# Moving the split operands of TensorE to other places modulo 512 bytes in SBUF

## The chip, the cores and the metric

The kernel runs on the 8 cores of one Trainium2 chip in a single launch, with no traffic between the cores. Its time is the device time of the slowest core in microseconds (us). The time before is 194.27 us, the median of three runs (194.15 to 194.69).

## The reference, cut to what matters

The input is 4 sequences of 512 tokens with 128 numbers each. Six residual blocks follow each other:

```
x = x + 0.5 * ffn0(norm(x))      # 8 experts, top 2, silu(x Wg) * (x Wu), then Wd; 176 hidden each
x = x + scan(norm(x))            # gated linear attention, a scan along the 512 tokens
x = x + 0.5 * ffn0(norm(x))
x = x + 0.5 * ffn1(norm(x))      # 8 experts, top 2, silu(x W1 + b1), then W2 + b2; 512 hidden each
x = x + spikes(norm(x))          # attention with spiking neurons
x = x + 0.5 * ffn1(norm(x))
```

The two feed-forward networks (FFN) hold most of the arithmetic. "First layer" below means ffn0 and "second layer" ffn1.

## The kernel before

Two cores share one sequence. Each core keeps all 512 tokens up to the attention and computes the last FFN for its own 256 only. A sequence is cut into two chunks ("halves") of 256 tokens (W = 256), so the FFNs come as calls: up0/down0 with instances 0 to 3 (two calls of ffn0 for each chunk) and up1/down1 with instances 0 to 2. Every engine has a written order of its steps (TENSOR_ORDER and so on), and semaphores alone tie the engines together. From the second call of ffn0 on, the expert products have to be more exact than one pass in the fast format fp32r gives. So both operands are split into a high part, rounded to fp32r, and a low part, which is the rest, and each product is made of three matmuls (`mm3`):

```
mm(dst, l_hi, r_hi, start, False)
mm(dst, l_lo, r_hi, False, False)
return mm(dst, l_hi, r_lo, False, stop)
```

The left operand is the one loaded into the array (128 columns, a weight tile: `w0_hi`, `w0_lo` in the first layer, `w1_hi`, `w1_lo` in the second; the profile shows both as w_hi and w_lo). The right one is streamed through it (256 columns): the tokens `xT_hi`, `xT_lo` in the up products, the hidden rows `h_hi`, `h_lo` in the down products of the second layer. In a row of the profile `bank<-xT_hi,w_lo` is the second of the three. The program makes 3 x 162 such matmuls on tokens and 3 x 88 on hidden rows, 750 in all. The first call of ffn0 and the down products of ffn0 are plain fp32 (`bank<-xT_whole,gw`, where raw0 lies in gw, and `bank<-w_down,hid`). ScalarE writes the high tokens (line 581), VectorE the low tokens (518) and the high rows h_hi (1276), VectorE and GpSimd the low rows h_lo (1286). Where a stage leaves TensorE without work, matmuls on a tile of zeros (`idle_rows`) stand in its order.

SBUF tensors are laid out in the order of the `sb(...)` calls, each start rounded up to 32 bytes. An `sb` call whose name begins with `to_line_of` allocates nothing that is used; it only moves what follows. The change therefore touches the allocation list alone.

Of the kernel before, what the change touches and what calls it, by code (L numbers as in the profile page):

```python
# [25 lines left out]
P = 128  # L26
# [212 lines left out]
def macaron(nc, a, out):  # L239
    ctx = ExitStack()  # L240
    with ctx:
        def sb(name, shape, dt=F32):
            return ctx.enter_context(nc.sbuf_tensor(name, shape, dt))
# [2 lines left out]
            return ctx.enter_context(nc.semaphore(name))  # L246


        w0_hi = sb("w0_hi", [P, 2 * H0, P], F32R)
        w0_lo = sb("w0_lo", [P, 2 * H0, P], F32R)  # L250
        w0_down = sb("w0_down", [P, H0, P])
        w1_hi = sb("w1_hi", [P, 2 * H1, P], F32R)
        w1_lo = sb("w1_lo", [P, 2 * H1, P], F32R)
# [30 lines left out]
        x = sb("x", [P, TT, P])  # L284
        idle_rows = sb("idle_rows", [P, W], BF16)
        x_own = sb("x_own", [P, T, P])
        xT_hi = sb("xT_hi", [P, HALVES, W], F32R)
        xT_lo = sb("xT_lo", [P, HALVES, W], F32R)
        xT_whole = sb("xT_whole", [P, HALVES, W])
        xn = sb("xn", [P, HALVES, T, P])  # L290
        stats = sb("stats", [P, HALVES, T, 6])
# [11 lines left out]


        RING = 3
        sb("to_line_of_hidden", [P, 64])
        s_buf = sb("s_buf", [P, 2, W])
        hid = sb("hid", [P, HIDS, 2 * W])
        h_hi = sb("h_hi", [P, RING, 2 * W], F32R)
        h_lo = sb("h_lo", [P, RING, 2 * W], F32R)  # L310

        y_buf = sb("y_buf", [P, 2, W])
        spread_raw = sb("spread_raw", [LO0 + E, P], BF16)

# [1338 lines left out]
```

## Time and profile before

| | before |
|---|---|
| median of 3 runs | 194.27 us |
| the profiled execution | 195.55 us |
| its span on the slowest core (7) | 193.8 us |
| spans of the 8 cores | 191.8 to 193.8 us |
| TensorE busy (matmuls) | 97% of the span |
| VectorE, ScalarE, GpSimd busy | 76%, 49%, 40% |
| chain that ended last, share of TensorE | 94% |

The profiled execution took 1.28 us more than the median, and 1.75 us of it lie outside the span of its slowest core. Busy times of matmuls overlap, since one starts while the one before still drains. The distance from one start to the next is therefore the price of a matmul, not its duration.

### The profile page before, as it was taken

The page shows a single profiled execution, that of the slowest core. Times are in us where ns is not written, and L with a number is a line of the kernel's source. Part 1 is how long each engine was busy: PE and PEld are TensorE (multiplying, and loading weights), DVE is VectorE, ACT ScalarE, POOL GpSimd, SP SyncE. Part 2 cuts the span into 40 slices and gives each one's busy share as a digit, 9 for nine tenths or more (in the row PEclk, how much of TensorE's full clock was granted, in tenths as well). Part 3 has the DMA queues.
Part 4 walks back from the last instruction along what each step waited for, and adds up shares of the span by engine and source line. Part 5 has one row for each costly group of instructions (what it writes and reads, how often), then busy time and mean ns, then how long its engine had stood idle before and what let it go on. Part 6 is the DMA issues. An engine that isn't in the chain of part 4 may idle for free.

```text
span 193.8 us, 4360 instructions; the slowest of 8 cores (191.8 to 193.8 us)
## 1 busy us (share of the span) xinstructions
PE 188.2 (97%) x1542; PEld 177.0 (91%) x1542; DVE 147.8 (76%) x460; ACT 95.5 (49%) x265; POOL 77.8 (40%) x94
## 2 busy tenths in 40 slices
PE   7999999999999999999999999999999989999993
PEld 5889998999898999999999999999988777999992
DVE  1288777899698778958979867989878966677853
ACT  3166454640550334552467747657475421676550
POOL 5110496001031056948655854146541611253620
PEclk9999999999999999999999999999999999998999
DMA  5999634000000005342000000000000000000000
GB/s 114 197 323 320 218 110 108 5 0 0 3 2 3 0 7 159 109 110 59 0 0 3 0 0 3 2 2 3 0 0 3 0 0 5 0 0 5 0 0 27
DMA packets 5383, 9.20 MB, mean 47 GB/s; under 512 B 754, under 2 KB 2162, under 8 KB 5362
## 3 DMA queue, kind: packets, MB, share of 16 engines
q1 hardware_dynamic: 5074, 8.83, 16.1%
q8 instruction: 12, 0.20, 0.4%
q10 hardware_dynamic: 288, 0.10, 0.2%
q14 instruction: 9, 0.07, 0.1%
HBM read 8.80 MB, written 0.13 MB: 46 GB/s over the span
## 4 chain that ended last, share of the span: by engine, by line
PE 94%; DVE 2%; issue 1%; POOL 1%; ACT 0%; DVEq 0%; POOLq 0%
PE bank L413 89%; PE bank L1335 3%; PE bank L561 1%; PE bank L628 0%; DVE x_own L1368 0%; POOL rstd L462 0%; ACT gw L1079 0%; DVE x_own L1350 0%; PE bank L556 0%; PE bank L753 0%; PE bank L550 0%; DVE fired L1089 0%; DVE stats L503 0%; PE bank L771 0%; DVE x_own L1109 0%
## 5 line engine op out<-in xcount | busy, mean ns | idle before, releaser
L413 PE MATMUL bank<-xT_hi,w_hi 128*128 128x256 f32 x162 | 48.9, 302 | 0.0
L1267 ACT ACTIVATE hid<-bank,cols 128x256 f32<-128x256 f32 x96 | 38.8, 477 | 18.3 <-PE bank L413 18.2
L413 PE MATMUL bank<-xT_lo,w_hi 128*128 128x256 f32 x162 | 45.3, 280 | 0.0
L413 PE MATMUL bank<-xT_hi,w_lo 128*128 128x256 f32 x162 | 45.3, 280 | 0.0
L1286 POOL TENSOR_TENSOR h_lo<-hid,h_hi 128x512 fp32r<-128x512 f32 x21 | 30.8, 1466 | 35.4 <-DVE h_hi L1276 35.4
L413 PEld LDWEIGHTS bank<-xT_hi,w_hi 128*128 128x128 f32 x162 | 30.7, 190 | 0.2 <-issue 0.2
L413 PEld LDWEIGHTS bank<-xT_hi,w_lo 128*128 128x128 f32 x162 | 30.8, 190 | 0.0
L413 PEld LDWEIGHTS bank<-xT_lo,w_hi 128*128 128x128 f32 x162 | 30.7, 190 | 0.0
L413 PE MATMUL bank<-idle_rows 128*128 128x256 bf16 x209 | 29.2, 292 | 1.2 <-POOL idle_rows L1587 1.1
L1161 ACT ACTIVATE s_buf<-bank 128x256 f32<-128x256 f32 x44 | 16.9, 384 | 25.5 <-PE bank L413 25.3
L1276 DVE CAST h_hi<-hid 128x512 fp32r<-128x512 f32 x44 | 23.3, 539 | 7.2 <-ACT hid L1267 3.8
L1436 POOL TENSOR_TENSOR w_lo<-raw,w_hi 128x256 fp32r<-128x256 f32 x32 | 22.7, 742 | 13.9 <-ACT w_hi L1428 13.8
L413 PE MATMUL bank<-h_hi,w_hi 128*128 128x256 f32 x88 | 26.1, 297 | 0.0
L413 PEld LDWEIGHTS bank<-idle_rows 128*128 128x128 bf16 x209 | 21.2, 105 | 5.4 <-POOL idle_rows L1587 1.1
L1168 DVE TENSOR_TENSOR hid<-bank,s_buf 128x256 f32<-128x256 f32 x44 | 18.4, 422 | 10.0 <-ACT s_buf L1161 9.5
L413 PE MATMUL bank<-h_lo,w_hi 128*128 128x256 f32 x88 | 24.9, 283 | 0.0
L413 PE MATMUL bank<-h_hi,w_lo 128*128 128x256 f32 x88 | 24.8, 282 | 0.0
L413 PE MATMUL bank<-w_down,hid 128*128 128x128 f32 x176 | 22.7, 275 | 0.0
L413 PEld LDWEIGHTS bank<-w_down,hid 128*128 128x128 f32 x176 | 21.4, 191 | 0.6 <-issue 0.5
L462 POOL TENSOR_TENSOR rstd<-mom,small 128x2 f32<-128x2 f32 x11 | 8.2, 747 | 32.0 <-DVE mom L458 32.0
L413 PEld LDWEIGHTS bank<-h_hi,w_lo 128*128 128x128 f32 x88 | 16.9, 192 | 0.1
L413 PEld LDWEIGHTS bank<-h_hi,w_hi 128*128 128x128 f32 x88 | 16.8, 191 | 0.2
(184 smaller groups left out, 332.3 us busy)
## 6 DMA issues: line engine op xcount, KB each, us to landing
raw<-in_w SPq DMA_DIRECT2D x16, 256.0 KB, 2.9
rows<-in_rows SPq DMA_DIRECT2D x1, 836.5 KB, 11.3
gw<-in_w SPq DMA_DIRECT2D x1, 512.0 KB, 8.4
w_down<-in_w SPq DMA_DIRECT2D x1, 448.0 KB, 9.9
gw<-in_w SPq DMA_DIRECT2D x1, 384.0 KB, 7.9
gw<-in_wt SPq DMA_DIRECT2D x1, 320.0 KB, 9.9
x<-in_x SPq DMA_DIRECT2D x2, 128.0 KB, 3.0
gw<-in_w SPq DMA_DIRECT2D x2, 128.0 KB, 4.7
```

The source lines that it names most:

```text
L413: return nc.tensor.matmul(dst, lhsT, rhs, start=start, stop=stop)
L462: return nc.gpsimd.tensor_tensor(dst, mo[:, :, 1], neg_half[:, 0:dst.shape[1]], ALU.pow)
L561: last = nc.tensor.transpose(side(c)[:, cut(t)], rows_[t], ident)
L1161: nc.scalar.activation(s_buf[:, n % 2, :], half_of(UP[n % 2], 0), ACT.Silu).then_inc(f_silu, 1)
L1168: nc.vector.tensor_tensor(half_of(hid[:, G % HIDS, :], t % 2), half_of(UP[n % 2], 1), s_buf[:, n % 2, :], ALU.mult).then_inc(f_hp, 1)
L1267: nc.scalar.activation(half_of(hid[:, G % HIDS, :], k), half_of(UP[G % 2], k), ACT.Silu, bias=cols[:, t:t + 1]).then_inc(m_silu, 1)
L1276: nc.vector.tensor_copy(h_hi[:, G % RING, :], hid[:, G % HIDS, :]).then_inc(m_hi, 1)
L1286: engine.tensor_tensor(h_lo[:, G % RING, :], hid[:, G % HIDS, :], h_hi[:, G % RING, :].bitcast(F32), ALU.subtract).then_inc(done, 1)
L1335: last = nc.tensor.transpose(half_of(SPREAD, 0)[:, cut(t)], y_buf[:, X % 2, cut(t)], ident)
L1436: nc.gpsimd.tensor_tensor(flat(w1_lo, low, low + w), raw1[:, k % W1_RING, part * w * P:(part + 1) * w * P], flat(w1_hi, low, low + w).bitc ...
```

## The change

Six dummy allocations are added and one is taken away. No instruction is added, removed, reordered or given another shape: apart from line numbers, the instruction list of each of the five engines reads the same.

```diff
+        sb("to_line_of_w0_hi", [P, 48])
         w0_hi = sb("w0_hi", [P, 2 * H0, P], F32R)
         w0_lo = sb("w0_lo", [P, 2 * H0, P], F32R)
+        sb("to_line_of_w0_down", [P, 80])
         w0_down = sb("w0_down", [P, H0, P])
...
         x_own = sb("x_own", [P, T, P])
+        sb("to_line_of_xT_hi", [P, 16])
         xT_hi = sb("xT_hi", [P, HALVES, W], F32R)
+        sb("to_line_of_xT_lo", [P, 16])
         xT_lo = sb("xT_lo", [P, HALVES, W], F32R)
+        sb("to_line_of_xT_whole", [P, 96])
         xT_whole = sb("xT_whole", [P, HALVES, W])
...
         RING = 3
-        sb("to_line_of_hidden", [P, 64])
         s_buf = sb("s_buf", [P, 2, W])
         hid = sb("hid", [P, HIDS, 2 * W])
+        sb("to_line_of_h_hi", [P, 112])
         h_hi = sb("h_hi", [P, RING, 2 * W], F32R)
+        sb("to_line_of_h_lo", [P, 16])
         h_lo = sb("h_lo", [P, RING, 2 * W], F32R)
 
+        sb("to_line_of_y_buf", [P, 64])
         y_buf = sb("y_buf", [P, 2, W])
```

A weight tile is 512 bytes in each partition, a chunk of tokens or rows 1,024, so all tiles of one tensor start at the same place modulo 512. The places, worked out from the sizes in the allocation list:

| tensor | before | after |
|---|---|---|
| w0_hi, w0_lo | 128 | 320 |
| w1_hi, w1_lo, w0_down | 128 | 128 |
| xT_hi | 64 | 128 |
| xT_lo | 64 | 192 |
| h_hi | 64 | 256 |
| h_lo | 64 | 320 |
| s_buf, hid | 64 | 320 |
| xT_whole, xn, x, y_buf, raw1, idle_rows | 64 | 64 |
| gw, gS, scores_sum | 320 | 320 |

s_buf and hid move too, because the dummy ahead of them is gone. All other tensors move by a whole multiple of 512 bytes or not at all.

## Rows read from the trace of the kernel before

**Rows 1.** The page's head and busy times, slowest core.

```profile
span 193.8 us, 4360 instructions; the slowest of 8 cores (191.8 to 193.8 us)
PE 188.2 (97%) x1542; PEld 177.0 (91%) x1542; DVE 147.8 (76%) x460; ACT 95.5 (49%) x265; POOL 77.8 (40%) x94
```

**Rows 2.** Waits of TensorE: who waited for whom, us, times, longest.

```profile
PE bank L413 <- POOL idle_rows L1587: 1.1, 1, 1.1
PE bank L413 <- DVE fired L1089: 0.6, 1, 0.6
PE bank L550 <- DVE x L1368: 0.4, 1, 0.4
```

**Rows 3.** Shares of the chain that ended last, by engine.

```profile
PE 94%; DVE 2%; issue 1%; POOL 1%; ACT 0%; DVEq 0%; POOLq 0%
```

**Rows 4.** Timeline, core 7, TensorE: start, duration, first and last start of 46 steps.

```profile
107.63 0.28 PE L413 MATMUL bank<-xT_hi,w_lo 128*128 128x256 f32 x1
...
113.05 0.28 PE L413 MATMUL bank<-xT_lo,w_hi 128*128 128x256 f32 x1
```

**Rows 5.** The same view, core 0, first and last start of 42 steps.

```profile
107.24 0.28 PE L413 MATMUL bank<-xT_lo,w_hi 128*128 128x256 f32 x1
...
112.00 0.28 PE L413 MATMUL bank<-xT_lo,w_hi 128*128 128x256 f32 x1
```

**Rows 6.** The same view, core 7: first and last product whose step is counted.

```profile
24.75 0.28 PE L413 MATMUL bank<-xT_hi,w_lo 128*128 128x256 f32 x1
...
187.70 0.28 PE L413 MATMUL bank<-h_hi,w_lo 128*128 128x256 f32 x1
```

**Rows 7.** Timeline of weight loads, core 7, start and duration, seven steps.

```profile
107.51 0.19 PEld L413 LDWEIGHTS bank<-xT_hi,w_lo 128*128 128x128 f32 x1
...
108.34 0.19 PEld L413 LDWEIGHTS bank<-xT_lo,w_hi 128*128 128x128 f32 x1
```

**Rows 8.** Timeline of other matmuls, core 7, merged where alike.

```profile
22.01 1.89 PE L413 MATMUL bank<-xT_whole,gw 128*128 128x256 f32 x8
91.63 1.06 PE L413 MATMUL bank<-w_down,hid 128*128 128x128 f32 x8
152.73 3.77 PE L413 MATMUL bank<-idle_rows 128*128 128x256 bf16 x33
189.40 1.16 PE L413 MATMUL bank<-raw,hid 128*128 128x128 f32 x8
```

**Rows 9.** Groups by form: count, busy us, mean ns of one, idle before.

```profile
L413 PE MATMUL bank<-w_down,hid 128*128 128x128 f32 x176 | 22.7, 275 | 0.0
L413 PE MATMUL bank<-xT_whole,gw 128*128 128x256 f32 x44 | 10.7, 383 | 0.0
L1161 ACT ACTIVATE s_buf<-bank 128x256 f32<-128x256 f32 x44 | 16.9, 384 | 25.5 <-PE bank L413 25.3
L1168 DVE TENSOR_TENSOR hid<-bank,s_buf 128x256 f32<-128x256 f32 x44 | 18.4, 422 | 10.0 <-ACT s_buf L1161 9.5
L839 DVE TENSOR_TENSOR gw<-gw 128x256 f32<-128x256 f32 x12 | 5.1, 422 | 0.6 <-PE bank L413 0.4
L518 DVE TENSOR_TENSOR xT_lo<-bank,xT_hi 128x256 fp32r<-128x256 f32 x5 | 2.1, 419 | 0.4 <-ACT xT_hi L581 0.4
```

**Rows 10.** Windows, core 7: busy us (count) of each engine, granted clock.

```profile
112.00:125.00 13.00, 13.00 (x114) 13.00 (x113) 9.92 (x27) 8.39 (x22) 4.62 (x3) 1.00 0.01 2
174.00:179.00 5.00, 5.00 (x40) 5.00 (x39) 3.68 (x12) 3.69 (x10) 2.23 (x2) 0.82 0.02 5
```

**Rows 11.** The same windows, core 0.

```profile
112.00:125.00 13.00, 13.00 (x116) 13.00 (x115) 10.16 (x31) 8.53 (x23) 5.10 (x4) 1.00 0.01 2
174.00:179.00 5.00, 5.00 (x46) 5.00 (x45) 4.53 (x12) 2.81 (x9) 3.29 (x2) 1.00 0.00 2
```

**Rows 12.** Span and mean granted clock of three cores.

```profile
core 0: 191.8 us, clock 1.000
core 1: 192.4 us, clock 1.000
core 7: 193.8 us, clock 0.995
```

## The prediction, made before the changed kernel was run

> **What bounds the kernel now.** I read the page first: TensorE is busy for 97% of the span [rows 1]. Busy time alone can mislead, since matmuls overlap, so the waits come next: TensorE waits 2.1 us in all, in three places [rows 2], and the chain that ended last runs 94% through TensorE [rows 3]. So the end is set by how fast TensorE steps from one matmul to the next, and a nanosecond on each of the 750 split products would be 0.75 us.
>
> Then I read that step from the timeline, as starts and not as durations. On core 7, from 107.63 to 113.05 us there are 46 steps of split products: (113.05 - 107.63) / 46 = 117.8 ns each [rows 4]. On core 0 in nearly the same place of the same program there are 42 steps: (112.00 - 107.24) / 42 = 113.3 ns [rows 5]. The granted clock is full in both stretches (the windows at 112 us show 1.00 [rows 10, 11]), nothing waits, the operands are the same. So one split product has **two step lengths, 113.3 and 117.8 ns**, 4.5 ns apart. In 13 us of this work the core with short steps gets 116 matmuls done where the other gets 114 [rows 10, 11].
>
> How often each occurs I counted over the timeline, from the start of a split product to the next such start: 696 steps on core 7, the first at 24.75 us, the last at 187.70 [rows 6]. 378 are long (116 to 121 ns), 219 short (up to 115), 99 longer, 64 of them where a group begins and 35 in a stretch with a lower granted clock (0.82 from 174 to 179 us, x40 matmuls against x46 on core 0 [rows 10, 11]). On core 0 the counts are 250 long, 377 short, 69 longer. The cores' spans go the same way: 191.8 us on core 0, 192.4 on core 1 (341 long), 193.8 on core 7, where the stretch of low clock adds some 0.9 us [rows 12].
>
> Two more things stand in the timeline. Within a group of products the length hardly changes once it has settled: on core 7 a short step is followed by a long one once in 190 times, a long one by a short one 24 times in 345, nearly all within the first few steps of a group. And a weight tile starts to load right behind each start, so both streams read SBUF at once; the loads step with the products, (108.34 - 107.51) / 7 = 118.6 ns, here as there [rows 7].
>
> **The change part by part.** It adds no instruction and moves none. Only addresses differ, so the price can only be in how long the same instructions take or step.
>
> *VectorE, ScalarE, GpSimd.* Their operands move from 64 to 128, 192, 256 or 320. A two-operand VectorE instruction of 128x256 takes 422 ns where it writes hid at 64, 422 ns in gw at 320, and 419 ns for xT_lo at 64 [rows 9]. A place of 64 and one of 320 cost the same here. I take 0 for all of them. If one in a chain did cost 10 ns more, TensorE's queue covers it, since it never waits for h_hi or h_lo [rows 2].
>
> *Plain fp32 and bf16 matmuls.* The trace has several pairs of places. Streamed w_down at 128 against loaded hid at 64 steps (1.06 - 0.275) / 7 = 112 ns; the last product's own duration is taken off [rows 8, 9]. raw1 at 64 against hid at 64: the eight of them take 1.16 us against 1.06, with a gap inside that the merged row doesn't part. Streamed xT_whole at 64 against gw, loaded from places in the stage buffer, steps (1.89 - 0.383) / 7 = 215 ns for twice the passes [rows 8, 9]. idle_rows steps some 109 ns (33 in 3.77 us, less one drain of 0.27) [rows 8]. No pair shows two lengths. hid moves to 320 in the 176 products of w_down; I take 0.
>
> *Split products with w0 (198 of them).* Weights minus tokens is 64 before; it becomes 192 for xT_hi and 128 for xT_lo.
>
> *Split products with w1 (552).* Weights minus streamed operand is 64 before for all. It becomes 0 and -64 for the tokens, -128 and -192 for the hidden rows. The three matmuls of a product no longer have one common distance.
>
> The trace of before has no split product at another distance, so their price has to be bounded. From below: every long step becomes short. On core 7 that is 378 x 4.5 = 1.70 us. Some 29 of the 378 lie between 60 and 90 us, in and around the scan, where idle matmuls fill TensorE and a faster product only makes room for waiting. That leaves 349 x 4.5 = 1.57 us. From above: every short step becomes long, 219 x 4.5 = 0.99 us on core 7. On core 0 it would be 377 x 4.5 = 1.70, which brings it to 193.5 us, still ahead of core 7. No row at full clock shows a steady step longer than 118 ns.
>
> What I take rests on how a length lasts. Through a group, weight tiles advance by 512 bytes, tokens and rows alternate, both by multiples of 512, and the length holds [rows 4, 5]. So if addresses matter at all, they matter modulo 512 or a part of it. The long step is then a repeated meeting of the load with the stream, which comes back each time because distance and timing are the same each time. The short step behaves like a rhythm that nothing breaks; the long one is broken now and then. With a distance that alternates between high and low the long step loses its repetition, the short one has nothing to lose. I expect most groups to settle at 113 ns. The first two steps of a group tend to be long in either case; with 64 groups, 128 long steps stay. Of the 250 that go, some 20 lie in the scan. The sum is 230 x 4.5 = 1.0 us. Waits that surface are small: TensorE's idle time next to this work is nil, but VectorE at 76% has its slack cut by 1 us in 100, which I price at nothing.
>
> Against the profiled execution: 195.55 - 1.0 = 194.5 us. That execution was 1.28 us above the median, so against the runs I forecast 194.27 - 1.07 = **193.2 us**. The 0.07 is rounding towards core 7, which sets the time and has the most long steps.
>
> **The rivals.**
> *Nothing happens.* The two lengths may come from timing alone, with no say of addresses. For it: two cores with the same addresses differ [rows 4, 5], and one and the same core has groups of either length at places that are equal modulo 512. The mix would be drawn anew, but the slowest core stays near where it is: 194.3 us, plus or minus 0.4. The Trainium skill, on the page "TensorE: Matmul & The Clock Gate", section "Step-by-step: what each phase is for", says that TensorE has two independent read ports and that loading the next tile takes no read bandwidth from the running matmul. By that rule this rival holds and the change is worth 0. The rows bear it out in part only: load and stream overlap at full rate, yet one product has two step lengths.
> *The long step becomes the rule.* A pair of distances that always meet, or three unlike distances that throw a group out of the short rhythm again and again, would make all steps long. It needs only one bad distance of the three, if the load that is late drags the next ones along. Against it stands only the once in 190; that was counted at one distance. The price is 219 x 4.5 = 0.99 us on core 7, at the median 195.3 us. It decides from the point where more steps turn long than turn short, that is when over 378 of 597 settled steps are long.
> *Other engines.* A new place of hid or h_lo that slows VectorE or GpSimd. It has to take more than the slack that shows as no wait of TensorE at all. 0.3 us at most.
>
> **How the numbers follow.** Most groups at the short step: 0.43, 193.2 us, own range 192.5 to 193.7. Nothing: 0.29, 194.3. Long as the rule: 0.25, 195.3. Other engines: 0.03, 194.6, or more. The low end of the whole range is all long steps gone, 194.27 - 1.57 = 192.7, less 0.4 for a step below 113 ns, since plain fp32 shows 112: 192.3. The high end is 195.3 plus 0.5 for a step a little longer than 118, 195.8. 0.3%, or 0.58 us, is about what a measurement of this kernel can tell from no change. Faster by more: 0.43; within: 0.29; slower by more: 0.28.
>
> **What would show it.** In the profile after, the stretch behind 107 us should have 113 ns from start to start on all cores, and windows of 13 us should hold 116 matmuls on core 7 too. The count of long steps on the slowest core should be near 130. VectorE's 422 ns and w_down's 112 ns should stand unchanged. The forecast is wrong if long steps stay at a third to a half on every core (addresses have no say), if the count goes beyond 378 on the slowest core, or if a third length appears. Should the long steps go but the time stay, a wait of TensorE for h_hi, h_lo or hid must have come up in their place.

## The result and the profile after

The changed kernel takes 196.03 us (median of 4 runs, 195.88 to 196.33), the kernel before 194.31 (194.15 to 194.69). The ratio is 1.0083, with a 95% interval of 1.0066 to 1.0101: slower by 1.72 us. The forecast was 193.2 us with a range up to 195.8, so both its direction and its range missed. Two single runs among those below, of 223.69 and 224.09 us, had a mean granted clock down to 0.81 on some cores and are left out of the ratios.

The head of the page after, its busy times, and the waits of TensorE look as they did [rows 1, 2]:

```profile
span 194.4 us, 4360 instructions; the slowest of 8 cores (193.3 to 194.4 us)
...
PE 188.7 (97%) x1542; PEld 177.4 (91%) x1542; DVE 147.2 (76%) x460; ACT 95.3 (49%) x265; POOL 77.9 (40%) x94
```

```profile
PE bank L420 <- POOL idle_rows L1594: 1.1, 1, 1.1
PE bank L420 <- DVE fired L1096: 0.6, 1, 0.6
PE bank L557 <- DVE x L1375: 0.4, 1, 0.4
```

TensorE still waits 2.1 us in all, at the same three places. Whoever stops here finds nothing that explains 1.7 us. The groups by form (count, busy us, mean ns, idle before) of the other engines and of plain fp32 do not move either: VectorE's 422 ns for hid, now at 320, 420 ns for xT_lo at 192, and 275 ns for w_down [rows 9]. For a matmul the step counts and not the duration: with hid now at 320, eight products of w_down take 1.05 us on core 0, so they step (1.05 - 0.275) / 7 = 111 ns, against 112 before [rows 8].

```profile
L1175 DVE TENSOR_TENSOR hid<-bank,s_buf 128x256 f32<-128x256 f32 x44 | 18.4, 422 | 10.1 <-ACT s_buf L1168 9.9
L525 DVE TENSOR_TENSOR xT_lo<-bank,xT_hi 128x256 fp32r<-128x256 f32 x5 | 2.1, 420 | 0.5 <-ACT xT_hi L588 0.4
L420 PE MATMUL bank<-w_down,hid 128*128 128x128 f32 x176 | 22.7, 275 | 0.0
...
91.78 1.05 PE L420 MATMUL bank<-w_down,hid 128*128 128x128 f32 x8
```

The difference shows in starts. In the timeline of core 0 (start, duration), the 17 steps from 110.07 to 112.07 us are (112.07 - 110.07) / 17 = 118 ns each, where the same core stepped by 113.3 ns before [rows 5]:

```profile
110.07 0.28 PE L420 MATMUL bank<-xT_hi,w_lo 128*128 128x256 f32 x1
110.19 0.28 PE L420 MATMUL bank<-xT_lo,w_hi 128*128 128x256 f32 x1
...
112.07 0.28 PE L420 MATMUL bank<-xT_hi,w_hi 128*128 128x256 f32 x1
```

The window of 13 us from 112 us on holds x113 matmuls on core 0 instead of 116 [rows 11], and x113 on core 7 instead of 114 [rows 10] (core 0 first, then core 7, from two answers; the number in brackets behind the first pair is that of TensorE):

```profile
112.00:125.00 13.00, 13.00 (x113) 13.00 (x113) 9.90 (x26) 8.11 (x22) 4.63 (x3) 1.00 0.01 2
...
112.00:125.00 13.00, 13.00 (x113) 13.00 (x113) 9.62 (x28) 8.88 (x23) 4.47 (x4) 1.00 0.01 2
```

Of 696 steps from split product to split product, counted as before but with "long" reaching to 124 ns, since steps of 122 and 123 ns have appeared:

| core | 0 | 1 | 2 | 3 | 4 | 5 | 6 | 7 |
|---|---|---|---|---|---|---|---|---|
| long before | 262 | 349 | 267 | 292 | 248 | 344 | 248 | 388 |
| long after | 554 | 555 | 553 | 550 | 556 | 552 | 555 | 556 |

The scatter between cores is gone. The 696 steps add up to 87.16 us on every core within 0.02. Before, on cores 0 to 3, where the clock was full at these products, they added up to 85.46 on average. The difference of 1.70 us is the size of the whole loss of 1.72. The spans agree: 192.15 us on the average of cores 0 to 3 before, 193.84 on the average of all eight after. That the two numbers match to 0.02 us is partly luck, since these are averages over cores of one execution each and the time is that of the slowest core: core 0 alone rises by 1.8 us (85.35 to 87.16), core 1 by 1.4 (85.73 to 87.14).

### The profile page after: what moved, and what is told of

Read it like the earlier page. It is cut to its first block, busy times and chain, and to the rows that moved or that the text cites. A ratio compares the mean times of both kernels' runs of the same rounds, so it can differ in the third digit from the quotient of the medians.

```text
span 194.4 us, 4360 instructions; the slowest of 8 cores (193.3 to 194.4 us)
## 1 busy us (share of the span) xinstructions
PE 188.7 (97%) x1542; PEld 177.4 (91%) x1542; DVE 147.2 (76%) x460; ACT 95.3 (49%) x265; POOL 77.9 (40%) x94
## 4 chain that ended last, share of the span: by engine, by line
PE 94%; DVE 2%; issue 1%; POOL 1%; ACT 0%; DVEq 0%; POOLq 0%
PE bank L420 89%; PE bank L1342 3%; PE bank L568 1%; PE bank L635 0%; DVE x_own L1375 0%; POOL rstd L469 0%; ACT gw L1086 0%; DVE x_own L1357 0%; PE bank L760 0%; PE bank L563 0%; PE bank L557 0%; DVE fired L1096 0%; DVE stats L510 0%; PE bank L778 0%; DVE x_own L1116 0%
## 5 line engine op out<-in xcount | busy, mean ns | idle before, releaser
L1283 DVE CAST h_hi<-hid 128x512 fp32r<-128x512 f32 x44 | 22.8, 525 | 7.9 <-PE bank L420 4.7
```

Source lines behind the costliest of these rows:

```text
L1283: nc.vector.tensor_copy(h_hi[:, G % RING, :], hid[:, G % HIDS, :]).then_inc(m_hi, 1)
```

## The experiments

All kernels are the one before with other dummy allocations, unless said. "Distance" is the place of the weights minus the place of the streamed operand, modulo 512; it was 64 everywhere before. "Mean step" is the mean over all eight cores of the steps up to 126 ns, in the one profiled execution of each kernel. The first theory says that each distance has its own step. The second says that only unlike places of high and low do harm.

### The parts of the change, one by one, and one common place

Tokens only:

```diff
+        sb("to_line_of_xT_hi", [P, 16])
         xT_hi = sb("xT_hi", [P, HALVES, W], F32R)
+        sb("to_line_of_xT_lo", [P, 16])
         xT_lo = sb("xT_lo", [P, HALVES, W], F32R)
+        sb("to_line_of_xT_whole", [P, 96])
```

> Only xT_hi (128) and xT_lo (192) are moved, all else as before. The profile of the changed kernel shows 550 long steps of 696 on every core. If the distance of load and stream sets the step (first theory), the token products alone turn long, about two thirds of all steps: the time rises by 0.8 to 1.3 us to 195.1 to 195.6, and the steps of the h products stay mixed. If only unlike places of high and low count (second theory), the same. If the rows h_hi and h_lo or w0 were the cause (third theory), the time stays at 194.3 within 0.4.

Measured: 195.69 us against 194.62, ratio 1.0062 (1.0043 to 1.0081). 539 long steps on the average core, 537 to 542 on each. The time is just above the 195.1 to 195.6 us that were expected. This one part makes most of the loss, and it also leaves the h products a mean of 116.6 instead of 115.8. They share groups with the tokens; that this is why is likely, but not shown.

Hidden rows only:

```diff
         hid = sb("hid", [P, HIDS, 2 * W])
+        sb("to_line_of_h_hi", [P, 48])
         h_hi = sb("h_hi", [P, RING, 2 * W], F32R)
+        sb("to_line_of_h_lo", [P, 16])
         h_lo = sb("h_lo", [P, RING, 2 * W], F32R)
+        sb("to_line_of_y_buf", [P, 64])
```

> Only h_hi (256) and h_lo (320) are moved. By distance or by unlikeness the 264 h products turn long, and because they alternate with token products the tokens behind them in the second layer may be pulled along: 0.4 to 1.0 us more, 194.7 to 195.3. If the tokens or w0 were the cause, 194.3 within 0.4.

Measured: 194.90 us, ratio 1.0021 (1.0012 to 1.0031). 391 long steps on the average core. The rise over the 194.62 us beside it is 0.28 us, less than the 0.4 to 1.0 that was expected: the h products rise from 115.8 to 118 ns, the token products of the second layer hardly (115.3 to 115.4).

Weights of the first layer only:

```diff
+        sb("to_line_of_w0_hi", [P, 48])
         w0_hi = sb("w0_hi", [P, 2 * H0, P], F32R)
         w0_lo = sb("w0_lo", [P, 2 * H0, P], F32R)
+        sb("to_line_of_w0_down", [P, 80])
```

> Only w0_hi and w0_lo are moved to 320, so the first layer's distance of weights minus tokens is 256, the same for high and low. By distance: the 198 products of the first layer change their step in either direction, at most 0.4 us on the time, since the scan covers some of them. By unlikeness: nothing changes, 194.3 within 0.3.

Measured: 194.84 us, ratio 1.0012 (1.0001 to 1.0022). The first layer's mean step rises from 115.8 to 118.6 ns on all cores alike, that of the second layer stays (115.3 for tokens, 115.6 for rows). High and low are alike here, so the second theory has no reason for this. The three ratios together give 0.95%, the changed kernel 0.83%.

One place for all four streamed operands, the one of the weights:

```diff
+        sb("to_line_of_xT_hi", [P, 16])
         xT_hi = sb("xT_hi", [P, HALVES, W], F32R)
         xT_lo = sb("xT_lo", [P, HALVES, W], F32R)
+        sb("to_line_of_xT_whole", [P, 112])
...
+        sb("to_line_of_h_hi", [P, 16])
         h_hi = sb("h_hi", [P, RING, 2 * W], F32R)
         h_lo = sb("h_lo", [P, RING, 2 * W], F32R)
+        sb("to_line_of_y_buf", [P, 112])
```

> xT_hi, xT_lo, h_hi and h_lo all begin at 128, as the weights do: distance 0, high and low alike. By unlikeness (second theory) the mix of before returns or improves: 250 to 400 long steps of 696 on a core, 193.5 to 194.6 us. By distance (first theory) all steps take one new length, and every core shows the same one: all short would be 192.7 us, all long 195.9.

Measured: 197.27 us, ratio 1.0144 (1.0125 to 1.0163), the slowest kernel measured with an interval, with high and low alike. The second theory falls here, and the first had expected 195.9 us at most. On core 7 the 46 steps that took 117.8 ns before [rows 4] take (114.01 - 108.49) / 46 = 120.0 ns:

```profile
108.49 0.28 PE L417 MATMUL bank<-xT_hi,w_lo 128*128 128x256 f32 x1
108.61 0.28 PE L417 MATMUL bank<-xT_lo,w_hi 128*128 128x256 f32 x1
...
114.01 0.28 PE L417 MATMUL bank<-xT_lo,w_hi 128*128 128x256 f32 x1
```

This is a third steady step, longer than both of before, and no core has more than a few steps under 116 ns: 2 of 696 on average.

### Other distances, high and low alike

Four kernels with one place each for the tokens, for the rows and for w0 (xT_hi and xT_lo at 96, 0, 448, 160; h_hi and h_lo at 32, 416, 320, 352; w0 at 256, 352, 352, 32). The edit of the first, the others have other numbers:

```diff
+        sb("to_line_of_w0_hi", [P, 32])
...
+        sb("to_line_of_w0_down", [P, 96])
...
+        sb("to_line_of_xT_hi", [P, 8])
...
+        sb("to_line_of_xT_whole", [P, 120])
...
+        sb("to_line_of_h_hi", [P, 120])
...
+        sb("to_line_of_y_buf", [P, 8])
```

> High and low alike; distance of weights minus streamed operand, modulo 512: second layer 32 for tokens (at 96) and 96 for rows (at 32), first layer 160 (w0 at 256). First theory (each distance has its own step): each of the three kinds shows one mean step between 113 and 120 ns, the same on all eight cores, and 32 lies between the 120 of distance 0 and the mixed 115 of distance 64. Second theory (only high and low at unlike places make it long): all three kinds show the mix of before, 113 and 118, mean about 115.5.

> The same with distances 128 for tokens (at 0) and 224 for rows (at 416) in the second layer, and 352 in the first (w0 at 352). First theory: steps of their own, and 128 near the 116 that low tokens at that distance showed in the first layer of the changed kernel. Second theory: the mix of before in all three.

> The same with distances 192 for tokens (at 448) and 320 for rows (at 320) in the second layer, and 416 in the first (w0 at 352). First theory: 192 and 320 near 118 to 119, as in the changed kernel, so about 195.5 us. Second theory: the mix of before, 194.5 us.

> The same with distances 480 for tokens (at 160) and 288 for rows (at 352) in the second layer, and 384 in the first (w0 at 32). First theory: steps of their own, 480 near the 120 of distance 0. Second theory: the mix of before in all three.

Measured, one time each beside 195.53 us for the kernel before: 197.66, 195.81, 195.36 and 195.68 us. A single time says little here; the steps say more, since each kind of product differs between the cores by 0.7 ns at most, in six of the twelve cases by 0.1 or less. They stand in the table below. The expectation that 32 lies between 0 and 64 holds (118.2), and so does that for 480, though less near to 120 (117.0). That for 128 near 116 missed: it is 118.4. That for 320 at 118 or 119 missed too: it is 116.1, and the mix of 113 and 118 is back there. That for 192 was 118 to 119 too; it is 117.4, and the short step is not gone there either. In the third kernel a group of tokens at distance 192 starts near 97 us and runs at the short step on seven of the eight cores; on core 0 its ten steps take (98.24 - 97.11) / 10 = 113 ns each:

```profile
97.11 0.28 PE L419 MATMUL bank<-xT_hi,w_lo 128*128 128x256 f32 x1
...
98.24 0.28 PE L419 MATMUL bank<-xT_lo,w_hi 128*128 128x256 f32 x1
```

### Is it the distance or the place?

Weights and streamed operands all moved by 192 bytes:

```diff
+        sb("to_line_of_w0_hi", [P, 48])
...
+        sb("to_line_of_w1_hi", [P, 48])
...
+        sb("to_line_of_xT_hi", [P, 48])
...
+        sb("to_line_of_h_hi", [P, 48])
```

(and dummies that bring what follows back to its place).

> Weights of both layers (320) and streamed operands (256) are all moved by 192 bytes from where they were before, so the distance stays 64 while every place is new. If the distance alone sets the step (first theory): the mix of 113 and 118 as before, mean 115.3 to 115.8, no core like another, 194.0 to 195.0 us. If a place modulo 512 itself counts (rival): one long step everywhere, mean 117 to 120, 195.5 us or more.

Measured: 194.56 us against 194.45, ratio 1.0004 (0.9987 to 1.0020). Every place is new, the distance is not, and both step lengths are back. On core 1 they stand a few microseconds apart: 22 steps from 103.46 to 106.05 us of 117.7 ns, then 42 from 108.60 to 113.36 of 113.3 ns.

```profile
103.46 0.28 PE L421 MATMUL bank<-h_hi,w_lo 128*128 128x256 f32 x1
...
106.05 0.28 PE L421 MATMUL bank<-h_lo,w_hi 128*128 128x256 f32 x1
...
108.60 0.28 PE L421 MATMUL bank<-xT_lo,w_hi 128*128 128x256 f32 x1
...
113.36 0.28 PE L421 MATMUL bank<-xT_lo,w_hi 128*128 128x256 f32 x1
```

One loose end: the first layer's products, at distance 64 as well, have 116.8 ns here against 115.8 before, with a spread between cores of 0.4 ns here and 0.8 there. So the place may have a small say of its own.

High at distance 64, low at distance 320:

```diff
         xT_hi = sb("xT_hi", [P, HALVES, W], F32R)
+        sb("to_line_of_xT_lo", [P, 64])
         xT_lo = sb("xT_lo", [P, HALVES, W], F32R)
+        sb("to_line_of_xT_whole", [P, 64])
...
         h_hi = sb("h_hi", [P, RING, 2 * W], F32R)
+        sb("to_line_of_h_lo", [P, 64])
         h_lo = sb("h_lo", [P, RING, 2 * W], F32R)
...
+        sb("to_line_of_y_buf", [P, 64])
```

> xT_hi and h_hi stay at 64 (distance 64), xT_lo and h_lo go to 320 (distance 320): high and low unlike, at the two distances that had the lowest means (115.5 and 116.1). If each pairing has its own price (first theory): mean about 115.7, 194.5 us within 0.5. If unlike places as such break the short rhythm (second theory): 118 or more and 195.5 us.

Measured: 194.33 us against 194.45, ratio 0.9979 (0.9958 to 0.9999). High and low are unlike, and nothing is lost. On core 4 the 43 steps from 107.92 to 112.79 us have 113.3 ns, and the 22 from 122.12 to 124.71 have 117.7:

```profile
107.92 0.28 PE L417 MATMUL bank<-xT_hi,w_lo 128*128 128x256 f32 x1
...
112.79 0.28 PE L417 MATMUL bank<-xT_lo,w_hi 128*128 128x256 f32 x1
...
122.12 0.28 PE L417 MATMUL bank<-xT_hi,w_lo 128*128 128x256 f32 x1
...
124.71 0.28 PE L417 MATMUL bank<-xT_lo,w_hi 128*128 128x256 f32 x1
```

Distances of 48 and 80, by starting 16 bytes inside a wider tensor:

```diff
-        xT_hi = sb("xT_hi", [P, HALVES, W], F32R)
+        xT_hi = inside("xT_hi", 4, [HALVES, W])   # begins 4 words in; the same for xT_lo
...
+        sb("to_line_of_h", [P, 128 - 8])
+        h_hi = inside("h_hi", 4, [RING, 2 * W])   # the same for h_lo
```

> Distances finer than 32 bytes, high and low alike: tokens at 80 (distance 48), hidden rows at 48 (distance 80) in both layers. If the step depends on the distance in grains of 16 bytes: means between those of the neighbours, 48 between 118.2 (of 32) and 115.5 (of 64), 80 between 115.5 and 118.0 (of 96), about 195.5 us. If 64 is good as a multiple of 64 only, both lie at 118 or more. If it is a grain of 64 that counts and 32 and 96 were bad for their half, also 118; a mean under 115 at either would point to a kernel that beats the one before.

Measured: 196.35 us, ratio 1.0096 (1.0072 to 1.0120). Means of 118.7 (48) and 119.0 (80) in the second layer, 119.0 (48) in the first. 16 bytes off is worse than 32 off; there is no slope towards 64 and nothing better than 64 beside it.

### What was still open

The distances of the changed kernel that had not been alone, high and low alike (tokens at 192, rows at 256, w0 at 384):

> High and low alike, at the distances of the changed kernel that have not been alone: 448 for tokens (at 192) and 384 for rows (at 256) in the second layer, 192 in the first (w0 at 384). First theory (each pairing has its step): 118 to 120 in all three kinds, the same on all cores, about 196 us. If they were long only in the mixture of the changed kernel: the mean near 115.5 and 194.5 us.

Measured: 196.35 us in a single run. Means of 117.6 (448), 118.0 (384) and 117.7 (192). Each is long by itself on average, if two of them a little less than expected. But at 448 one group of tokens runs at the short step on every core, and at 192 one group of the first layer does on cores 5 and 7. Core 0 at 448, (97.85 - 96.72) / 10 = 113 ns:

```profile
96.72 0.28 PE L419 MATMUL bank<-xT_hi,w_lo 128*128 128x256 f32 x1
...
97.85 0.28 PE L419 MATMUL bank<-xT_lo,w_hi 128*128 128x256 f32 x1
```

The kernel with distances 64 and 320 again:

> The kernel with high at distance 64 and low at distance 320, again. If the gain is real: ratio 0.997 to 0.999, mean sum of steps 85.5 us a core against 85.9. If it was the draw of groups: ratio 1.000 within 0.001.

Measured: ratio 1.0004 (0.9983 to 1.0025). The sum of steps is 85.46 us on the average core, just that of cores 0 to 3 before. The gain of the first time was the draw; there is none.

The same two distances the other way round (xT_hi and h_hi at 320, xT_lo and h_lo at 64):

> High operands at distance 320 and low ones at 64, the other way round. By distance the mean lies between the 115.5 of 64 and the 116.1 of 320, nearer to the latter, since two of three matmuls stream the high part: 194.3 to 195.0 us, both step lengths present. If 320 were only good in the place of the low part: 117 or more, 195.5 us.

Measured: 194.40 us, ratio 0.9995 (0.9975 to 1.0014). Means of 115.3 and 115.8. It doesn't matter which part has which.

The changed kernel with s_buf and hid back at 64:

```diff
         RING = 3
+        sb("to_line_of_hidden", [P, 64])
         s_buf = sb("s_buf", [P, 2, W])
         hid = sb("hid", [P, HIDS, 2 * W])
-        sb("to_line_of_h_hi", [P, 112])
+        sb("to_line_of_h_hi", [P, 48])
```

> The changed kernel with s_buf and hid back at 64. If they had no share: 196.0 us within 0.4 and 550 long steps of 696 on each core. If the move of hid was part of the loss: 195.4 or less.

Measured: 196.04 us, ratio 1.0076 (1.0049 to 1.0102), 552 long steps, a sum of 87.16 us, the same to the last digit as the changed kernel. These two tensors had no share.

### All distances together

Mean step in ns by distance, high and low alike; the right half is the left plus 256:

| distance | step | measured on | distance | step | measured on |
|---|---|---|---|---|---|
| 0 | 119.8 / 119.1 | second / first layer | 256 | 118.6 | first layer |
| 32 | 118.2 | tokens | 288 | 118.1 | rows |
| 48 | 118.7 / 119.0 | tokens / first layer | | | |
| **64** | **115.3 to 115.8** | all, kernel before | **320** | **116.1** | rows |
| 80 | 119.0 | rows | | | |
| 96 | 118.1 | rows | 352 | 117.9 | first layer |
| 128 | 118.4 | tokens | 384 | 118.0 / 118.9 | rows / first layer |
| 160 | 119.3 | first layer | 416 | 119.3 | first layer |
| **192** | 117.4 / 117.7 | tokens / first layer | **448** | 117.6 | tokens |
| 224 | 117.2 | rows | 480 | 117.0 | tokens |

("Tokens" and "rows" are those of the second layer.) One distance can differ by up to 0.9 ns between kinds of product (384), and the two halves differ by 0.5 at most where the same kind was measured in both. Four of the 18 distances tried have whole groups at 113 ns, and they lie 128 bytes apart: at 64 and 320 such groups are common, at 192 and 448 they are a few. At the other fourteen no core shows more than two short steps (up to 115 ns) in a row.

## Why the prediction was wrong

**What bounds the kernel, and what to count: right.** The end followed TensorE's steps alone. The added time in the steps (1.70 us on average) is about the loss (1.72), with no new wait.

**Two step lengths, set by something modulo 512: right as far as it went.** The places matter, by the distance between load and stream. The rival "nothing happens" fell with them. The rule that stood beside it, that loading the next tile takes no read bandwidth from the running matmul (the Trainium skill, "TensorE: Matmul & The Clock Gate", "Step-by-step: what each phase is for"), does not hold here as a rule by which places cost nothing. At full clock the same instruction has mean steps from 115.3 to 119.8 ns, and what sets them is mainly where its two operands lie to each other: moved together they leave the time alone (1.0004), moved apart they cost up to 1.44%. The measurement decides. One count was off: there are 54 groups (750 products less 696 steps), not 64, so by the prediction's own reckoning 108 long steps would have stayed and not 128, which makes 0.09 us. And no row stood behind the last 0.07 us of its gain.

**The failed step: "With a distance that alternates between high and low the long step loses its repetition, the short one has nothing to lose."** The short step had everything to lose. In the changed kernel no group keeps it: of 696 steps some 70 on each core are short, none with another short one behind it, and the mean is 118.0. The new distances are long on average without any alternation too (0: 119.8; 128: 118.4; 384: 118.0; 448: 117.6). Where both distances are good, alternation changes nothing (ratio 1.0004 and 0.9995). Where one of the two is bad, the good one loses its short steps as well: rows at 320 alone have 116.1, rows at 384 and 320 in turn 118.4. I had read "once in 190" as a stable rhythm. It was stable at one distance, which was all that the trace held. A distance that often allows 113 ns turned out to be the exception: 2 of 18, with 2 more that allow it in a few groups.

**The bound above: too low.** It took 118 ns as the longest steady step because no row showed a longer one. Distance 0 has 120.0, and the changed kernel has 236 steps of 119 to 123 ns on the average core, against 54 before. The end of the range, 195.8, was missed by 0.2 us.

**The rival that came true, "the long step becomes the rule": right in kind, priced too low.** It was given 0.99 us from the steps that core 7 had left to lose. But core 7's span held 0.9 us of lower clock that the median runs need not have had: a run of the kernel before that took 194.27 us has 192.4 us on its slowest core. The price of core 0, 377 x 4.5 = 1.70 us, stood beside it and is near the measured 1.72. That is partly luck, as core 0's own steps rose by 1.8 us, but the direction is shown: once all cores are alike, the slowest core is a typical one plus its own loss.

**Other engines and plain fp32 at nothing: right.** 422 and 420 ns as before, a step of 111 ns for w_down, and no effect of s_buf and hid.

**Still open.** Why the distance of the load and the stream counts, whether the two meet in SBUF at all, and why 64 and 320 are best, is not shown. The price of a mixture is not the mean of its parts: tokens at 0 and 448 should give (2 x 119.7 + 117.6) / 3 = 119.0 ns and have 118.0, rows at 384 and 320 should give (2 x 118.0 + 116.1) / 3 = 117.4 and have 118.4. What decides between 113 and 118 ns in a group at distance 64 was not tried, though it is worth up to some 1.6 us (an estimate: 349 long steps x 4.5 ns on core 1).

## What to carry to other kernels

Where TensorE is the bound and loads a new tile for each matmul, read the distance from start to start, core by core: two lengths of one instruction at full clock are a lead that busy times and waits hide. Before moving an operand, ask whether the trace holds a single row at the new distance; if not, a good step that exists now is something that can be lost, and has to be priced at the core that has most of it. Keep tensors that are read together at a tested distance (here 64 or 320 bytes modulo 512) and pin it down with explicit padding, since any allocation ahead of them can shift it.

## What the runs showed of the hardware that was not expected

The step of an fp32r matmul of 256 columns with its own fp32 weight load of 128 depends on the distance of the two operands in SBUF. At 64 and 320 bytes it is 113.3 or 117.8 ns, 115.3 to 116.1 on average (116.8 in the first layer once both operands were moved by 192); at sixteen other distances the mean is 117 to 120, and nearly the same again after 256 bytes. Whole groups at 113 ns occur at 64, 192, 320 and 448 alone. Moving both operands by 192 leaves the time alone (1.0004, 0.9987 to 1.0020). 16 bytes off 64 costs more (118.7 and 119.0) than 32 bytes off (118.2 and 118.1). And the bad distances of the changed kernel make all cores alike: 550 to 556 long steps after, 248 to 388 before.
